# Sixteen products on zeros at the start, another order of banks in the first h1, and one ring of seven banks in the second feed-forward

**Profile.** The page is one execution under the profiler, slowest core; times in us unless marked ns, Lnnn a source line. Parts: engine busy times, 40 slices in busy tenths (PEclk is TensorE's granted clock), DMA queues, the critical chain, the costliest instruction groups (busy, mean ns, idle before and its releaser), DMA issues.

```text
span 145.1 us, 3240 instructions; the slowest of 8 cores (143.5 to 145.1 us)
## 1 busy us (share of the span) xinstructions
PE 131.1 (90%) x920; PEld 98.3 (68%) x920; DVE 82.1 (57%) x209; ACT 88.7 (61%) x196; POOL 35.7 (25%) x64
## 2 busy tenths in 40 slices
PE   4799789999889999999999999698699977999992
PEld 1268589999745465766566564444499755999992
DVE  1628886563496699989848800024475767552011
ACT  4026898742467799488738678662453168996520
POOL 6335750000448060015105133312200133200000
DMA  3968003511100000000000000000000000000002
GB/s 78 241 208 256 17 5 97 160 71 20 56 0 2 0 7 0 0 0 0 7 0 0 0 5 0 0 5 0 2 0 5 0 0 7 0 5 5 5 0 72
DMA packets 2612, 4.84 MB, mean 33 GB/s; under 512 B 672, under 2 KB 1056, under 8 KB 2592
## 3 DMA queue, kind: packets, MB, share of 16 engines
q1 hardware_dynamic: 2448, 4.56, 11.4%
q10 hardware_dynamic: 144, 0.01, 0.1%
HBM read 4.30 MB, written 0.26 MB: 31 GB/s over the span
## 4 chain that ended last, share of the span: by engine, by line
PE 77%; DVE 6%; issue 5%; ACT 5%; DMA 2%; POOL 2%; DVEq 0%; ACTq 0%; POOLq 0%
PE psum L413 22%; PE psum L900 9%; PE psum L447 8%; PE psum L860 7%; PE psum L934 7%; PE psum L301 4%; PE psum L833 4%; PE psum L310 4%; PE psum L862 2%; DMA x<-in_x 2%; ACT wide L845 2%; PE psum L726 2%; PE psum L250 2%; PE psum L326 1%; PE psum L963 1%
## 5 line engine op out<-in xcount | busy, mean ns | idle before, releaser
L413 PE MATMUL psum<-wide,h 128*128 128x256 f32 x256 | 31.7, 284 | 1.5 <-POOL wide L380 1.1
L413 PEld LDWEIGHTS psum<-wide,h 128*128 128x128 f32 x256 | 30.9, 192 | 2.1 <-issue 2.1
L869 DVE TENSOR_REDUCE neg_max<-psum 128x1 f32<-128x384 f32 (+3 forms) x44 | 25.7, 637 | 4.5 <-PE psum L862 3.9
L911 ACT ACTIVATE place<-psum 128x512 f32<-128x512 f32 x40 | 22.2, 617 | 9.5 <-PE psum L900 9.3
L860 PE MATMUL psum<-wide,qT 128*128 128x512 f32 (+1 forms) x44 | 18.0, 426 | 0.7 <-ACT qT L839 0.4
L900 PE MATMUL psum<-qT,wide 128*128 128x384 f32 (+2 forms) x64 | 17.9, 356 | 0.3
L922 POOL TENSOR_SCALAR_AFFINE_SELECT place<-place 128x512 f32<-128x512 f32 x16 | 10.0, 635 | 31.8 <-ACT place L911 31.8
L726 PE MATMUL psum<-zero 128*128 128x512 bf16 x44 | 14.1, 448 | 1.9 <-DVE ones L1167 1.9
L183 POOL TENSOR_TENSOR ln_factor<-ln_base,exponent 128x2 f32<-128x2 f32 x8 | 5.6, 694 | 32.4 <-DVE ln_base L163 32.1
L437 ACT ACTIVATE hy<-psum,scales 128x256 f32<-128x256 f32 x16 | 7.6, 476 | 9.2 <-PE psum L413 8.9
L900 PEld LDWEIGHTS psum<-qT,wide 128*128 128x128 f32 x64 | 10.3, 192 | 3.1 <-issue 2.8
(11 more groups left out here) (114 smaller groups left out, 212.0 us busy)
## 6 DMA issues: line engine op xcount, KB each, us to landing
raw_h<-in_ffn_h SPq DMA_DIRECT2D x4, 512.0 KB, 5.0
raw_w<-in_ffn_w SPq DMA_DIRECT2D x2, 256.0 KB, 4.0
place<-in_attn_w SPq DMA_DIRECT2D x2, 256.0 KB, 3.5
x<-in_x SPq DMA_DIRECT2D x1, 256.0 KB, 3.3
w<-in_ffn_w SPq DMA_DIRECT2D x1, 256.0 KB, 2.8
wa<-in_attn_qkvo SPq DMA_DIRECT2D x1, 256.0 KB, 3.0
iw<-in_attn_w SPq DMA_DIRECT2D x1, 256.0 KB, 2.7
out_x<-x SPq DMA_DIRECT2D x2, 128.0 KB, 1.8
```

The source lines that it names most:

```text
L413: last = pe.matmul(bank, w[:, k, cols], self.b.H[:, j, src, k, dp], start=(k == 0 and dp == HI), stop=(k == KC - 1 and dp == LO))
L869: v.tensor_reduce(neg_max[:, c % 2, i, r0:r0 + n], seen, AX_X, ALU.max, negate=True).then_inc(X.read["dve"], 1)
L911: act.activation(PT[:, c % 2, u], psum[:, score_bank(n), :], ACT.Exp, scale=SCALE).then_inc(exps, 1)
```

**Starting point.**

- median of 3 runs: 146.72 us (146.61 to 147.06)
- profiled execution, its own time: 146.68 us
- its span on the slowest core (core 0): 145.1 us
- spans of the eight cores: 145.1, 143.6, 144.0, 143.5, 143.9, 143.8, 144.0, 143.8 us
- TensorE busy: 131.1 us, 90% of the span
- ScalarE, VectorE, GpSimd busy: 88.7, 82.1, 35.7 us
- chain that ended last, by engine: TensorE 77%, VectorE 6%, "issue" 5%, ScalarE 5%, DMA 2%, GpSimd 2%
- its largest line: L413 (h1 and h2), 22%

**Computes.**

```python
def ffn(x):                     # ternary weights w1, w2, h1, h2, w3, one scale for each output
    h = silu(tlin(x, w1)) * tlin(x, w2)         # 128 -> 512
    h = gelu(tlin(h, h1))                       # 512 -> 512
    h = gelu(tlin(h, h2))                       # 512 -> 512
    return tlin(h, w3)                          # 512 -> 128

x = x + 0.5 * ffn(layernorm(x))
x = x + attention_block(layernorm(x))   # RMS norm, causal attention with 16 heads, gated inner feed-forward
x = x + 0.5 * ffn(layernorm(x))
```

**Modification.** At the start TensorE runs sixteen products on zeros instead of ten. In the first feed-forward the ring of five banks for h1 and h2 begins with bank 2 instead of bank 0. In the last feed-forward the gate layer, h1 and h2 share a ring of seven banks instead of five. There VectorE's gated product of chunk 0 of half 1 now comes before the low parts of chunks 2 and 3 of half 0; the order of the others stays.

```diff
 def first_uses():
-    ring = cycle([0, 1, 2, 3, 4])
+    ring = cycle([2, 3, 4, 0, 1])
     gate_ring = cycle([0, 1, 2, 3, 4, 6, 7])
...
     uses += gated_uses("ia", 1, range(IY_AFTER, KC), ring) + [(("iy", 1), "dve", 1), (("xT", "a", 0), "dve", 0)]
+    ring = cycle([2, 3, 4, 5, 6, 1, 0])
     uses += gated_uses("a", 0, range(2), ring) + [(("xT", "a", 1), "dve", 7)] + gated_uses("a", 0, range(2, KC), ring)
...
-KEEP_CLOCK = {"start": 10, "xT f": 2, "hT 0": 2, "hT 1": 2, "qkv 3": 5, "columns 2": 3, "max": 6,
+KEEP_CLOCK = {"start": 16, "xT f": 2, "hT 0": 2, "hT 1": 2, "qkv 3": 5, "columns 2": 3, "max": 6,
...
                 f2.dve_xT(dve, "a", 1, None)
-                for j in range(HALVES):
-                    for c in range(KC):
-                        if j > 0 or c > 1:
-                            f2.dve_gated(dve, j, c, scales[:, 1])
-                    f2.dve_gated_lo(dve, j, 2)
-                    f2.dve_gated_lo(dve, j, 3)
+                for j, c in ((0, 2), (0, 3), (1, 0)):
+                    f2.dve_gated(dve, j, c, scales[:, 1])
+                f2.dve_gated_lo(dve, 0, 2)
+                f2.dve_gated_lo(dve, 0, 3)
+                for c in (1, 2, 3):
+                    f2.dve_gated(dve, 1, c, scales[:, 1])
+                for c in (2, 3):
+                    f2.dve_gated_lo(dve, 1, c)
```

**Forecast.** TensorE was taken to set the time in all three places changed. Gains of 0.45 + 0.6 + 0.7 = 1.75 us, less 0.2 for later waits, gave a forecast of 145.2 us, between 144.5 and 146.2.

**Effect.** The edit saved 1.2% of the run time.

The changed kernel takes 145.18 us (median of 4 executions, 145.11 to 145.35) against 146.67 us before (4 executions, 146.56 to 147.06): a ratio of 0.9881, 95% interval 0.9851 to 0.9911, 1.49 us less. The forecast was 145.2 us. Of the kernel before, three executions over 1.5% above its fastest are left out of the figures of the experiments.

What follows compares the result with a forecast made beforehand.

Steps and rivals of the forecast that it cites:

- The start, forecast at 0.45 us: Kernel start: sixteen products leave no idle time before the transposes; core 0 begins its 24 gating products at 10.3, 0.45 us earlier.
- the other cores lose about 0.45 us and stay below: Kernel start: the cores other than core 0 lose about 0.45 us to the added products and stay below core 0.
- The first h1, forecast at 0.6 us: Before the first h1 product, idle 1.15 us: banks read earlier save 0.6 us, the branch still costing some 0.4 us idle.
- Banks read earlier let the sequencer pass at once: First h1: with banks read earlier, TensorE's sequencer need not wait for silu's last read, ending at 17.65; 0.6 us gained.
- the releaser that the profile named (GpSimd): First h1: the profile row's GpSimd releaser was not believed, since the halves this product needs came earlier; no size given.
- a flag that makes the term nothing: First h1: if loading the flag's value held the product instead, the 0.6 us term is nothing; no separate chance given.
- The last feed-forward, forecast at 0.7 us: Second feed-forward: seven banks remove TensorE's 0.68 us wait for VectorE and about 0.15 us of smaller gaps; 0.7 us taken.
- costs a little of it: Second feed-forward: one gated product ahead of two low halves on VectorE loses a little gain, since h1 waits for those halves.
- The 0.2 us taken off for later waits: Whole kernel: 0.2 us subtracted from the summed 1.75 us gain for what later waits keep.
- The slower outcome that I named: Start: clock rises only after the sixteen, transposes cold and 1.7 us later, other terms only 0.5 us: 147.9 us; slower 0.06.

**Why the prediction was right in its sum, and where it was wrong.**

The main cause of the measured 1.49 us is the last feed-forward: from the second x transposes to the first h1 product TensorE took 5.54 us before and 4.50 after, on every core. The second cause is the start: with ten products on zeros some core usually ran its transposes and first gating products cold, that is at the lower of TensorE's two clock rates, and the slowest core counts. On the two traces the start gives 0.49 us; over executions it weighs about as much as the last feed-forward: the changed kernel lost 0.95 us with ten products put back alone, and 0.88 us with five banks put back alone. So the 1.49 depends on how often the kernel before had a late core in its four executions. In another group it had a median of 147.14 us over 11 (145.42 to 147.57), and the changed kernel with only its first h1 banks put back took 145.13 beside it, 2.0 us less.

**The start, forecast at 0.45 us.** The step was that sixteen products leave no idle time ahead of the transposes, that the clock rises among them, and that the slowest core begins its 24 gating products at 10.3 us. It held in the main: the slowest core began them at 10.30 instead of 10.79, a gain of 0.49. The clock rose among the sixteen on all 40 cores traced with them, as they took at most 6.44 us and sixteen at 443 ns would take 7.1. The missing gap is not what counts: 8 of the 40 cores still had 0.31 to 0.74 us idle before the transposes, and ran them at the full rate. With ten products, both cores that were late in the traces were among the eight, of sixteen cores traced, on which all ten had run cold (4.42 or 4.43 us); the other six of these were not late.

For the median over executions the 0.45 us was too small. With ten products put back, ten executions had a median of 146.13 us, 0.95 above the changed kernel. I had taken one trace's late core as typical, while one to three of eight cores can be late, and by more: up to 145.1 us of span against some 142.8. The latest of them, eight cores at 144.7 us or more, had a mean granted clock of 0.988; no trace was kept of one, so what made them later than the others stays open, but in 21 executions with sixteen products no core was under 0.997. I also said that the other cores lose about 0.45 us and stay below. They lost 0.40 on average, but one went from 9.27 to 10.30 and is now the slowest, while core 0 itself came to 10.04: that 10.30 met the forecast is partly luck. The two of ten executions without a late core took 144.65 and 144.89 us, faster than any of the changed kernel (145.11 at best) or of it with its first h1 banks put back (145.00). The six more products are an insurance: some 0.3 to 0.5 us paid always, 0.5 to 1.5 us saved in the eight of ten executions that had a late core.

The Trainium skill, "TensorE: Matmul & The Clock Gate", Part 1, says that TensorE runs at half rate until it has been busy for a while, and that one kernel has a different number of cold products from execution to execution. The traces agree: the same ten products took from 3.64 to 4.43 us on the eight cores before, and on core 4 they took 3.64 us in that execution and 3.98 in the one with ten products put back.

**The first h1, forecast at 0.6 us.** This is the step that failed, "Banks read earlier let the sequencer pass at once". The idle time before the first h1 product did not shrink, it went from 1.15 to 1.27 us, and with the old order of banks put back alone the kernel took 145.13 us against 145.18. I had excluded the releaser that the profile named (GpSimd) and then taken the next wait in the code as the cause, because a silu read ended 0.87 us ahead of the product. The sequencer's own rows show the cause: after VectorE has written the flag, TensorE's sequencer loads it (493 ns), takes some 0.6 us to the branch, in which five semaphore waits stand, one every 0.1 us, and needs 220 ns for the branch before, 344 after. When it asks for the bank, at 17.8 us, the bank has been read since 17.65, and the wait passes at the pace of the others. With flag and branch taken out there the idle time vanished and the kernel took 144.72 us. The prediction did name this possibility, as a flag that makes the term nothing, and gave it too little weight.

**The last feed-forward, forecast at 0.7 us.** Right in kind, mis-sized: 1.04 us. I counted the 0.68 us in which TensorE waited for a bank and 0.15 of small gaps, and charged VectorE's new order against them, "costs a little of it". It is the other way: seven banks with the old order give 0.49 us (5.05 us), the new order with five banks nothing (5.54), both together 1.04. With more banks the wait moves on to h1, whose first bank is freed by a gated product of VectorE; the new order does this one ahead of two low halves, 0.59 us earlier than the old (3.26 us after the x transposes against 3.85), and h1 did not have to stop for these low halves instead (with the change TensorE's sequencer passes their three waits 0.1 us apart).

**The 0.2 us taken off for later waits, and the sum.** Nothing was lost behind the three places. Between the first h1 and the last feed-forward 0.17 us less passed; at the end it was 0.09 more, which is less than the cores differ there. The forecast of 145.2 us met 145.18 by luck: an h1 term that was 0.7 too high stood against a last feed-forward 0.34 too low, the 0.2 taken off, and the 0.08 and 0.04 of the rest: on the traces 0.49 - 0.11 + 0.17 + 1.04 - 0.09 = 1.5. The slower outcome that I named, a core still cold after sixteen products, was seen on none of the 40 core traces of kernels with sixteen: no pair of first transposes took over 0.41 us there, against 0.66 on core 0 before.

**What stays open.** With ten products put back the -0.17 is gone (99.21 and 99.22 us again on its core 0 and core 1), as is the +0.12 of the branch; they come with the six more products, not with banks or order. The stretch in the last feed-forward also took 4.57 or 4.58 us there, and 4.58 or 4.59 with flag and branch moved at the first h1, against 4.50. That all this is where instructions lie in memory is only argued. How much of the 1.49 us is the start cannot be said closely: it is 0.49 us by the two traces and 0.95 by the executions.

**What to carry to other kernels.**

When several cores count by the slowest, read the start on all of them: products on zeros that cost the typical core 0.3 to 0.5 us can pay if they keep the worst one at the full rate. A bank wait is not gone when the ring is longer; look for the read that frees the next layer's first bank, and place that read ahead of work that is needed later. And when a matmul starts late behind a flag and a branch, read the sequencer's rows (load, waits, branch) before the data's, and go by when a wait starts, not by how long it is: a releaser that ended long before is not one, nor is the next one in the code.

**What the hardware showed beyond what I expected.**

- The same compare-and-branch of TensorE's sequencer took 216 to 220 ns with ten products ahead of it (16 cores) and 344 to 350 ns with sixteen, whatever the order of banks (32 cores). The Trainium skill, "Advanced Engine Details and Errata", Control Flow Timing, gives about 108 ns for a compare-and-branch; the measured values are two to over three times that, and they decide here.
- The load of a flag into a register of TensorE's sequencer took 488 to 497 ns the first time in each trace and 302 to 314 ns the two times after.
- The granted clock of the profile reads 1.00 through the whole start, also while ten products of 512 columns took 4.43 us, 443 ns each. That is the 1.2 GHz level by its duration (512 columns at 1.2 GHz are 427 ns, at 2.4 GHz 213). The column doesn't show this; the durations do.
